# Raw inputs transposed and projected with late factors, and one pool of seven PSUM banks

**Trace summary.** One profiled execution on the slowest core, in us unless ns is written; L12 is line 12 of the kernel. 1 busy time (PEld: TensorE's weight loads), 2 busy tenths in 40 slices (PEclk: granted clock), 3 DMA queues, 4 the chain that ended last, 5 costly groups with the idle time before them and its releaser, 6 DMA issues.

```text
span 388.3 us, 10327 instructions
## 1 busy us (share of the span) xinstructions
PE 337.8 (87%) x4430; PEld 173.7 (45%) x4430; DVE 295.0 (76%) x734; ACT 292.4 (75%) x279; POOL 9.7 (3%) x34
## 2 busy tenths in 40 slices
PE   1439989899989999999999999999999999995183
PEld 0325444445434544553453545544534543464152
DVE  4895898799989959869969485999794168187943
ACT  2258979699999889779979677998889999852040
POOL 7200000000000000000000000000000000000000
PEclk9999999999999999999999999999999999999655
DMA  7000000000000000000000000000000000011000
GB/s 203 22 0 2 2 2 3 3 2 2 2 3 2 2 3 2 2 3 2 2 2 2 1 2 3 2 2 2 2 2 2 3 3 2 2 30 54 0 2 27
DMA packets 6674, 3.86 MB, mean 10 GB/s; under 512 B 1062, under 2 KB 6502, under 8 KB 6630
## 3 DMA queue, kind: packets, MB, share of 16 engines
q1 hardware_dynamic: 5766, 2.73, 2.5%
q10 hardware_dynamic: 864, 0.49, 0.5%
HBM read 2.17 MB, written 1.05 MB: 8 GB/s over the span
## 4 chain that ended last, share of the span: by engine, by line
PE 47%; DVE 38%; ACT 5%; issue 5%; DVEq 0%; ACTq 0%
PE o_acc L1181 20%; PE scores L1140 9%; PE scratch L1290 4%; ACT probs L1093 4%; PE scratch L1308 2%; PE scratch L1229 2%; DVE o_sb L1499 2%; PE scores L1145 2%; PE scores L1126 2%; PE scratch L1264 1%; DVE q_tmp L1371 1%; DVE q_tmp L1369 1%; DVE q_tmp L1363 1%; DVE QT_global L1562 1%; PE scratch L1250 1%
## 5 line engine op out<-in xcount | busy, mean ns | idle before, releaser
L1093 ACT ACTIVATE probs<-scores 128x1536 f32<-128x1536 f32 (+1 forms) x231 | 270.5, 1240 | 44.0 <-PE scores L1140 18.6
L1181 PE MATMUL o_acc<-probs,Vg 128*32 128x256 f32 (+1 forms) x2304 | 151.5, 376 | 0.8 <-DVE o_sb L1499 0.5
L1140 PE MATMUL scores<-QT_global,KT_g 32*128 32x512 f16 (+3 forms) x640 | 82.0, 356 | 3.8 <-ACT probs L1093 2.4
L1181 PEld LDWEIGHTS o_acc<-probs,Vg 128*32 128x32 f32 x2304 | 58.3, 109 | 54.1 <-issue 27.7
L1140 PEld LDWEIGHTS scores<-QT_global,KT_g 32*128 32x128 f16 x640 | 21.5, 92 | 65.5 <-issue 37.2
L1290 PE MATMUL scratch<-wguT,xqT 128*128 128x352 f32 x64 | 24.1, 487 | 0.6 <-DVE h L1634 0.5
L1499 DVE STREAM_TRANSPOSE o_sb<-o_acc 128x512 f32<-128x512 f32 x16 | 11.4, 713 | 16.6 <-PE o_acc L1181 16.1
L1156 PE MATMUL scores<-eye,causal 32*128 32x128 f16 x256 | 18.2, 222 | 0.0
L1250 PE MATMUL scratch<-ident,k_wide_local 128*128 128x128 f16 x64 | 5.9, 243 | 9.9 <-DVE q_stack_local L1485 9.9
L1250 PE MATMUL scratch<-ident,k_wide_global 128*128 128x128 f16 x64 | 5.2, 242 | 10.6 <-ACT k_wide_global L1053 10.2
L1290 PEld LDWEIGHTS scratch<-wguT,xqT 128*128 128x128 f32 x64 | 10.3, 189 | 8.8 <-DVE h L1634 3.5
(11 more groups left out here) (181 smaller groups left out, 412.0 us busy)
## 6 DMA issues: line engine op xcount, KB each, us to landing
x_sb<-in_L_attn_hidden SPq DMA_DIRECT2D x4, 256.0 KB, 4.3
out<-x_sb SPq DMA_DIRECT2D x4, 256.0 KB, 2.3
rope_sb<-rope_tables ACTq DMA_DIRECT2D x1, 256.0 KB, 3.7
hq<-in_L_ffn_w_gate SPq DMA_DIRECT2D x1, 176.0 KB
hq<-in_L_ffn_w_up SPq DMA_DIRECT2D x1, 176.0 KB
wd_raw<-in_L_ffn_w_down SPq DMA_DIRECT2D x1, 176.0 KB, 4.8
l_wq_raw<-in_L_attn_l_wq ACTq DMA_DIRECT2D x1, 64.0 KB, 3.6
g_wq_raw<-in_L_attn_g_wq SPq DMA_DIRECT2D x1, 64.0 KB, 3.3
```

Source lines behind the costliest of these rows:

```text
L1093: nc.scalar.activation(probs[:, u["slot"]:u["slot"] + nb, 0:wide], scores[:, u["bank"]:u["bank"] + nb, 0:wide], ACT.Exp, scale=EXP_SCALE). ...
L1140: mm = nc.tensor.matmul(scores[:, u["bank"] + i, p.col:p.col + size], KT["global"][rows, p.g, 0, p.k0:p.k0 + P], qt[:, p.lo:p.hi], start=j ...
L1181: mm = nc.tensor.matmul(o_acc[RQ * i:RQ * (i + 1), lo:hi], v, probs[:, plan.slot_of[RG * n + i], at:at + hi - lo], start=q.first and part ...
```

**Timings so far.**

- median of 3 runs: 393.63 us (390.07 to 393.76)
- profiled execution: 390.36 us, its span 388.3 us
- busy of the span: PE 337.8 (87%), DVE 295.0 (76%), ACT 292.4 (75%)
- exponentials (L1093): 231, 270.5 us busy

**Computes.**

```python
def attn(x):                                            # x = layernorm(hidden)
    x = x + global_latent_attn(rmsnorm(x, norm1_w), ...)  # causal, k and v through a latent of 32
    return x + local_gqa_attn(rmsnorm(x, norm2_w), ...)   # only the last 32 tokens
# in both: q, k = qk_norm(rope(q)), qk_norm(rope(k)); softmax(q k / sqrt(8)) v; @ wo
def ffn(x):
    return fp4_linear(silu(fp4_linear(x, w_gate)) * fp4_linear(x, w_up), w_down)
```

**Modification.** RMS norm multiplies a token by one factor, and this factor commutes with transposing and projecting. The change transposes and projects the tokens without it. Values get the factor when they are copied out of PSUM; queries and keys are normalised by head anyway, so only the epsilon of that norm is scaled. The root behind the factor becomes an item of its own (`root`), after `norm`. Local values are projected with queries and keys by token (`v_tok`) and then moved into their windows by matmuls with columns of the identity (`projv`). The seven PSUM banks become one pool: a score unit takes the longest free run of banks, up to three and at least two, and any other job takes one free bank. Constants of the plan change.

```diff
-SETS = (3, 2)
-SCRATCH = 7 - sum(SETS)
+BANKS = 7
+UNIT, LEAST = 3, 2
-LATE_LOCAL = NC - 2
+LATE_LOCAL = NC - 3
-PATIENCE = 0.7
-HELP_LATE, HELP_BUSY = 0.0, 0.1
-F32_TURN, F16_TURN = 0.27, 0.06
-FFN_FROM, FFN_TO = 60.0, 260.0
-QK_RANK, PV_RANK = 1.25, 1.4
-BLOCK_PACE, KEYS_LEAD = 0.45, 30.0
+PATIENCE = 0
+HELP_LATE, HELP_BUSY = 0.6, 0.1
+F32_TURN, F16_TURN = 0.12, 0.057
+FFN_FROM, FFN_TO = 90.0, 280.0
+QK_RANK, PV_RANK = 1.0, 1.1
+BLOCK_PACE, KEYS_LEAD = 0.55, 20.0
...
+    roots = {k: [("root", k, c) for c in range(NC)] for k in ("global", "local")}
+    return {"key_roots": roots["global"], "value_roots": roots["local"], "turns": [], ...
...
+    def free_run(self, t):
+        best = (0, 0)
+        for lo in range(BANKS):
+            n = 0
+            while n < UNIT and lo + n < BANKS and self.bank_free[lo + n] <= t:
+                n += 1
+            if n > best[1]:
+                best = (lo, n)
+        return best
+
+    def free_bank(self, t):
+        free = [b for b in range(BANKS) if self.bank_free[b] <= t]
+        return min(free, key=lambda b: (min(b, BANKS - 1 - b) if b < BANKS - 1 else -1, -b)) if free else None
...
-        room = SETS[n % 2]
+        bank, room = self.free_run(t)
...
-                and (n < 2 or (len(self.exp_end) > n - 2 and self.exp_end[n - 2] <= t))):
+                and (n < 2 or (len(self.exp_end) > n - 2 and self.exp_end[n - 2] <= t))
+                and self.free_run(t)[1] >= min(LEAST, RG * len(self.quads) - self.next_block)):
...
 turn_x:
-                    for signal, count in seen.item("norm", k, c):
-                        pe.wait_ge(signal, count)
+                    if k == "global":
+                        for signal, count in seen.step(("norm", k, c), 2 * SIZES[c]):
+                            pe.wait_ge(signal, count)
+                    else:
+                        for signal, count in seen.item("wo", "global", c):
+                            pe.wait_ge(signal, count)
+                    of = xn if k == "global" else x1
-                        mm = nc.tensor.transpose(b[:, P * t:P * (t + 1)], xr[k][:, t, :], ident[:])
+                        mm = nc.tensor.transpose(b[:, P * t:P * (t + 1)], of[:, FIRST[c] + t, :], ident[:])
...
 proj:
-                    width = QC + 2 * KC if k == "global" else QC + KC
+                    width = QC + 2 * KC
...
 projv:
-                        mm = nc.tensor.matmul(b[KW * (part % 2):KW * (part % 2 + 1), at:at + KC],
-                                              xT["local"][:, k0:k0 + KW], w_qkv["local"][:, QC + KC:QC + 2 * KC],
-                                              start=True, stop=True)
+                        cols = slice(n * KC * i, n * KC * (i + 1))
+                        if i:
+                            mm = nc.tensor.matmul(b[half:half + KW, cols], ident[:, RQ * (i - 1):RQ * (i + 1)], tiles,
+                                                  start=True, stop=True, skip_group_check=True)
+                            continue
+                        nc.tensor.matmul(b[half:half + RQ, cols], ident[:, P - RQ:P], before,
+                                         start=True, stop=True, skip_group_check=True)
+                        nc.tensor.matmul(b[half + RQ:half + KW, cols], ident[:, 0:RQ], tiles,
+                                         start=True, stop=True, skip_group_check=True)
...
 proj, values out of PSUM:
+                        return v.tensor_scalar(to, of, value_factor(item, op), None, ALU.mult)
 rope, op 3:
-                    return v.tensor_scalar(nx, nu, 1.0 / (HD * QK_SCALE ** 2), RMS_EPS / QK_SCALE ** 2, ALU.mult, ALU.add)
+                    return v.scalar_tensor_tensor(nx.rearrange("p (t h) -> p t h", h=nhk), nu.rearrange("p (t h) -> p t h", h=nhk),
+                                                  1.0 / (HD * QK_SCALE ** 2), eps, ALU.mult, ALU.add)
```

More of the change, by code:

```diff
@@ L194, in make_chains @@
         ffn += [("turn_h", u, 0), ("turn_h", u, 1), ("down", u)]
-    return {"turns": [], "between": between, "post": post, "local": local, "keys": keys, "ffn": ffn, "final": final}
+    roots = {k: [("root", k, c) for c in range(NC)] for k in ("global", "local")}
+    return {"key_roots": roots["global"], "value_roots": roots["local"], "turns": [], "between": between, "post": post, "local": local, "keys": keys, "ffn": ffn, "final": final}
 RSQRT = 9
 def f32_mm(n):
-    return n * 4 / 2400 + 0.06
+    return n * 4 / 2400 + 0.026
 def pe_parts(item):
@@ L212, in pe_parts @@
         _, k, c, half = item
-        return [f32_mm(QC + 2 * KC if k == "global" else QC + KC)] * min(2, SIZES[c] - 2 * half)
+        return [f32_mm(QC + 2 * KC)] * min(2, SIZES[c] - 2 * half)
     if kind == "projv":
-        return [0.4] * SIZES[item[1]]
+        return [0.14 * (RG + 1)] * 2
     if kind == "k_turn":
@@ L272, in steps @@
         n = SIZES[item[2]]
-        small = 0.17
         ops = [(0.29, ()) for _ in range(n)] + [(0.18, (i,)) for i in range(n)]
-        ops += [(small, tuple(range(n, 2 * n)))] * 2 + [(one(P * n), tuple(range(n, 2 * n)), by_tile(n))]
-        ops += [(small, (2 * n, 2 * n + 1))] + [(small, (2 * n + 2 + i,)) for i in range(1, RSQRT)]
-        return ops + [(one(P * n), (2 * n + 2, 2 * n + 2 + RSQRT), by_tile(n))]
+        ops += [(one(P * n), tuple(range(n, 2 * n)), by_tile(n))] + [(0.17, tuple(range(n, 2 * n)))] * 2
+        return ops + [(0.17, (2 * n + 2,))]
     if kind == "norm":
[L279 to L282, removed]
+        n = tokens(item[2])
+        return [(one(n), (), act(n)), (one(n), (0,)), (0.17, (1,)), (0.17, (2,))]
+    if kind == "root":
+        return chained([0.17] * RSQRT)
     if kind == "xn":
@@ L293, in steps @@
     if kind == "turn_x":
-        n = tokens(item[2])
-        return [(0.18, ()), (one(n), (0,), act(n))] if item[1] == "local" and item[2] else [(one(n), (), act(n))]
+        return [(one(tokens(item[2])), (), act(tokens(item[2])))]
     if kind == "proj":
@@ L298, in steps @@
         n = min(2, SIZES[c] - 2 * half)
-        return [(one(n * (QC + KC)), (), act(n * (QC + KC)))] + [(0.19, (), act(32))] * (n if k == "global" else 0)
+        return [(one(n * (QC + KC)), (), act(n * (QC + KC)))] + [(0.19, (), act(32) + 0.09)] * n
     if kind == "projv":
@@ L339, in __init__ @@
         self.slot_of, self.head_of_ring = {}, 0
-        self.bank, self.before_on_bank, self.bank_user, self.bank_free = {}, {}, [None] * SCRATCH, [0.0] * SCRATCH
+        self.bank, self.before_on_bank = {}, {}
+        self.bank_user, self.bank_free = [None] * BANKS, [0.0] * BANKS
         self.tanh_queue = []
@@ L393, in pe_ready @@
         if kind == "turn_x":
-            return self.seen("DVE", ("norm",) + item[1:])
+            k, c = item[1:]
+            return self.seen("DVE", ("wo", "global", c)) if k == "local" else self.op_done.get((("norm", k, c), 2 * SIZES[c]), 1e9)
         if kind == "proj":
@@ L399, in pe_ready @@
             c = item[1]
-            t = self.seen("DVE", ("turn_x", "local", c))
+            t = max(self.seen("DVE", ("proj", "local", c, i)) for i in range(n_proj(c)))
             if c >= LOCAL_BUFS and self.quads_done <= self.last_quad.get(("local", c - LOCAL_BUFS, GROUP_PAIRS - 1), 1e9):
@@ L433, in step_ready @@
         elif kind == "xn":
-            t = self.seen("DVE", ("norm", "global", item[1]))
+            t = max(self.seen("DVE", ("root", "global", item[1])), self.seen("DVE", ("turn_x", "global", item[1])))
         elif kind == "rope":
@@ L458, in step_ready @@
             t = max(self.seen("DVE", ("wo", "global", item[1])), self.seen("DVE", ("down", tiles_of(item[1])[-1] // 2)))
-        elif kind == "proj" and engine == "ACT" and item[2]:
-            t = max(t, self.seen("DVE", ("rope", item[1], item[2] - 1)))
+        elif kind == "proj":
+            if engine == "ACT" and item[2]:
+                t = max(t, self.seen("DVE", ("rope", item[1], item[2] - 1)))
+            if op:
+                t = max(t, self.seen("DVE", ("root",) + item[1:3]))
+        elif kind == "root":
+            t = self.seen("DVE", ("norm",) + item[1:])
         ends = [self.op_done[item, i] for i in steps(item)[op][1]]
@@ L492, in make_unit @@
         self.next_block += len(blocks)
-        u = dict(n=n, blocks=blocks, width=self.quads[blocks[0] // RG].width, bank=0 if n % 2 == 0 else SETS[0],
+        u = dict(n=n, blocks=blocks, width=self.quads[blocks[0] // RG].width, bank=bank,
                  slot=self.ring_place(len(blocks)))
+        u["before"] = [x for x in dict.fromkeys(self.bank_user[bank:bank + len(blocks)]) if x is not None]
         for i, b in enumerate(blocks):
             self.slot_of[b] = u["slot"] + i
+            self.bank_user[bank + i], self.bank_free[bank + i] = ("exp", n), 1e9
         self.units.append(u)
@@ L503, in qk_time @@
         t = u["width"] / 2400 + 0.03 * sum(len(self.quads[b // RG].diagonal) for b in u["blocks"])
-        return t + u["width"] / 2400 if local else t
```

(116 more changed lines are left out.)

33 lines of the change are left out of this document (20 added, 13 removed).

**Outcome.** Faster: a run takes 2.9% less time than it did.

The new kernel takes 381.47 us (median of 4 runs, 379.0 to 382.8) against 393.12 us before: the ratio is 0.971, with a 95% interval of 0.964 to 0.979. Its profiled execution has 379.01 us and a span of 377.2 us.

A forecast was written before the change was run, and what follows sets the result against it. TensorE was taken to set the pace in the middle, leaving the time within reach at the two ends. Gains of 3 (start) + 4 (end) + 3 (held-back chunk, longer units, middle) = 10 us gave 383.5 us, range 376 to 392.

The forecast's parts named there:

- The pool can win back at most the few idle microseconds of the middle: Middle, 150 to 200 us: TensorE is busy 49.2 of 50 us, so a bank pool gains little unless matmuls get denser.
- the longer units shared 3 us with two other things: Held-back local chunk 1 filling the end gap, longer score units and the middle's idle microseconds: 3 us together.
- Start, 3 us less: First global chunk's chain at the start: loses nine root steps and a scaling, about 3 us.
- End, 4 us less: Chain before the last local chunk: root runs beside transposes and projection, scaling and window copy go, about 4 us less.
- Other jobs taking the pool's banks: Feed-forward jobs split the banks, units mostly pairs: exponentials and bank waits cost 12 us, giving 397 us; slower by over 1% 0.11.

**Why the time was met and the reasons were mostly not.**

The main cause of the gain is that TensorE, the limit of the middle (from the first exponential to the last global values), makes its scores in fewer and larger groups. The score matmuls of one unit (32 rows each) run side by side in 0.39 us whether they are one, two or three, and there are 200 units instead of 231. The same 636 score matmuls, their masks and the value matmuls keep TensorE busy 13.5 us less in the middle stage. With the order and the exponentials kept and the third block of 33 units issued one entry later in TensorE's order, the kernel took 394.4 us instead of 381.5: 12.9 us, more than the whole gain of 11.7 us. The denser groups are not enough by themselves: with the old constants the new kernel took 397.1 us. The Trainium skill, "TensorEngine Tiling (Array Packing)", Key Properties, says that different tiles of the array can load weights and multiply in parallel; the trace agrees, with 0.39 us for one block of 32 rows, for two and for three.

- **The pool can win back at most the few idle microseconds of the middle, unless the matmuls themselves get denser.** This step of the forecast failed. The exception that the sentence names was the case, and it was not sized: the longer units shared 3 us with two other things. The middle lost 20.6 us: 13.5 by denser groups and 9.3 by FFN matmuls that moved behind it, less 2.6 us of added idle time. Those 9.3 us were no gain in the whole, as the two ends together grew by 9.5. The trace before already showed two blocks and three at the same 0.39 us, a group every 0.32 us of TensorE's time; 31 fewer units times 0.32 is 9.9 us, an estimate, against the 8.8 us that the scores alone took less.
- **Start, 3 us less, since the first chunk's chain loses nine small steps of the root and a scaling.** The first exponential came 2.7 us later (30.6 instead of 27.9 us; 29.4 and 29.8 us in two runs that plan the same order). The steps did go: with the old constants in the new kernel it came at 26.3 us, 1.6 us earlier. Under the new ones VectorE puts steps of the FFN weights' rounding (`q_tmp`) between those of this chain. New kernel, chain of waits:

```profile
17.24 0.60 DVE q_tmp L1432
...
17.99 0.40 DVE rot_b_global L1545
...
19.91 0.60 DVE q_tmp L1434
```

- **End, 4 us less off the last local chunk's chain, where the same kind of steps goes.** Their size was right: from the end of the addition that gives x1 to the first scores of that chunk it was 23.6 us before and 19.2 us in the new kernel with the old constants. In the new kernel itself it is 32.2 us, since rounding, gates and down projections of the FFN stand between its steps (`h` below):

```profile
345.62 0.42 DVE h L1711
346.04 0.15 DVE nx_local L1542
...
348.12 0.44 DVE h L1716
```

- **Other jobs taking the pool's banks, so that most units are pairs (the way to slower).** This did not happen: 181 of 200 units are of three. A wait for banks did show with the old constants in the new kernel: scores waited 14.5 us for exponentials to free them.
- **ScalarE.** Its fixed cost is not the gain: with 230 exponentials instead of 200, and the order kept, the new kernel took 382.1 us, and ScalarE was busy 1.5 us more. The Trainium skill, "ScalarE: Activation LUTs", What ACT_TABLE_LOAD costs, gives an activation 186 ns beside its 0.833 ns an element and says that back-to-back ones overlap by about 93 ns. The trace agrees: an exponential of 1,536 columns lasts 1,468 ns, and 13 in a row take 17.81 us, 1.37 us each.

So 10 us were forecast as 3 + 4 + 3 (start, end, and everything in the middle with the local chunk that is held back), and 11.1 us of span came as -2.7 - 6.8 + 20.6. That the sums agree is luck. The parts do not stand alone: the constants alone took 453 us, pool and late factors with the old constants 397, pool and constants with the factor early 424, units capped at three and two by turns 418. In each of these four the fixed order of the engines' work is planned anew when the kernel is built, so the differences are no prices of single parts. What the late factors are worth inside the new kernel stays open, and so does what holding the local chunk back is worth; shown is only that, with the old constants, the chain is 1.6 us shorter at the start and 4.4 us at the end.

**What to carry to other kernels.**

Where matmuls on separate rows run side by side, count groups and not matmuls: a third block in a group cost nothing here, and a block on its own took as long as three. Before saying that a full engine can't be sped up, look in the trace for pieces of different size that take the same time. And a gain in a stage that is full may be given out elsewhere: here work that had been hidden in the middle moved to the ends and used up what the shorter chains had won there.

**What the runs showed of the hardware.**

A granted clock of 1.00 in a row need not mean that TensorE ran at the higher of its two levels (1.2 and 2.4 GHz). In the start TensorE was empty from 15 to 20 us before, in the new kernel, and in the new kernel with the old constants. The rows of the first two read 1.00 all through the start (the earlier trace rows too); those of the third read 0.66 from 15 to 20 us and 0.50 from 20 to 30. But the same 16 transposes of the first keys took the same time. New kernel:

```profile
27.62 1.86 PE L1312 MATMUL scores<-ident,k_wide_global 128*128 128x128 f16 x16 [5.35 <-DVE q_tmp L1428]
```

and with the old constants:

```profile
23.37 1.87 PE L1312 MATMUL scores<-ident,k_wide_global 128*128 128x128 f16 x16 [10.21 <-ACT k_wide_global L1098]
```

They took 1.86 to 1.91 us in all eight profiles of this study, and 16 transposes of the local keys in the middle 1.18 us (new kernel with the old constants, 166.93 us). The first 16 value matmuls of the new kernel took 1.94 us at 35.18 us, and the 16 at 160.63 us took 1.07. The first record of the clock in the traces stands at 34.0 us before and at 37.0 us in the new kernel, and it is there that the matmuls become faster. So in both TensorE ran at the lower level from the keys' transposes until then, and a row that reads 1.00 ahead of the first record is no measurement. How the clock stood before those transposes in these two stays open.
